# Routing two expert layers inside the attention of a four-layer gated transformer kernel

## The chip, the cores and the metric

The kernel runs on one core of a Trainium2 chip. Its time is the device time of one execution, in microseconds (us). The engines are PE (TensorE), DVE (VectorE), ACT (ScalarE), POOL (GpSimd) and SP (SyncE); each runs its own instructions in order and they wait for each other on semaphores. POOL also issues the indirect transfers (gather and scatter by an index per row), SP the plain ones.

## The reference

64 sequences of 64 tokens, 128 features: 4096 tokens. Four layers, each a cross-attention and an expert network, both added to x behind a gate. What matters here are the expert networks of the second and fourth layer (layers 1 and 3 in the code, which counts from 0). Both send each token to one expert of eight:

```python
# layer 1 (top 1, sigmoid gate, one shared expert); layer 3 (top 1, bias on the logits)
logits = xf @ router              # [4096, 8]; layer 3: + gate_b
top1   = argmax(logits, axis=-1)
# layer 1: input of the chosen expert is x * sigmoid(logits[top1]); width 352, silu(x w1) * (x w3) @ w2
#          out = shared(x) + chosen(x * gate)
# layer 3: out = relu(x @ w1[e].T + b1[e]) @ w2[e].T + b2[e] for e = top1; width 512
x = x + tanh(g_xattn[i]) * attention_i(layernorm(x), ctx)
x = x + tanh(g_ffn[i])   * experts_i(layernorm(x))
```

## The kernel before

The tokens lie as 32 tiles (NT) of 128 tokens, in 8 groups (NG) of four tiles (GT). x stays in SBUF for the whole kernel. All engines pass through the same stages: first layer norm, attention 0, experts 0, attention 1, experts 1, and so on.

**Attention 1 and 3** (`a13_pe`, `a13_act`, `a13_dve`, `a13_pool`, lines 675 to 989) are one software pipeline, unrolled over u = 0 to NT+5. In step u each engine does, in this order: PE the output matmul of tile u-4 (L702), the scores of tile u (L715), the turning of the probabilities of tile u-2 (L727), the projections of tile u+2 (L684, L685, L688) and the head sums of u-2 (L738); DVE the update of x for tile u-4 (L866), the row maximum and centring of tile u (L878, L884; in layer 3 first L873, which adds the position bias) and the sum and reciprocal of tile u-1 (L894, L903; in layer 3 L898 between them); POOL the scaling of the probabilities of tile u-2 (L951), the expansion of the keys of tile u+1 (L943), and the bias product of u+1 (L933, layer 3) or the biased rows (L958, layer 1). Once in four steps there is a layer norm of a finished group of tiles: statistics on DVE (L274, L279) in steps u = 7, 11, ...; a Newton iteration of 16 small operations on POOL (L304 to L968) in steps 8, 12, ...; normalisation on ACT (L826) and turning on PE (L749), evicted by ACT (L397), in steps 9, 13, .... The result is kept by token (`xn_sb` in layer 1, `slab1` in layer 3) and by feature (`xt_sb`).

**Routing** (`route_pe`, `route_act`, `route_dve`) starts when the last group of `xt_sb` is there. Group by group the router matmul (L1470) gives logits with the expert on the partition, ACT evicts them (L1503, L1500), PE turns them (L1453), DVE copies them (L1592). Then DVE goes through the maximum, the one-hot choice, and PE counts with two matmuls (L1480, L1481) how many tokens before this one chose each expert. `slots` (L1554 to L1585) makes of it, in 34 linked operations, how many blocks of 256 rows (BW) each expert fills, which expert each of the 24 blocks (NB) belongs to (`wrow_sb`), and each token's row in the sorted table (`slot_sb`): experts lie one behind the other, each rounded up to whole blocks. In layer 1 the rows are then multiplied by the gate (`scale_rows`, L1913).

**Dispatch and blocks.** POOL (`blocks_pool`) waits for the slots, gathers the weights of the first four blocks (L1934), scatters the 32 tiles' rows to the DRAM table `slots_x` (L1950), then gathers the further weights as blocks finish. In layer 1, PE, ACT and DVE meanwhile compute the shared expert (L2045, L2048, L2111, L2148, L2058). SP (`blocks_sync`) waits until all rows are scattered, loads four blocks ahead (L1996) and stores finished ones to `slots_y` (L2003); table addresses come from the loop counter. PE turns a block (L1725), multiplies (layer 3 L1735, L1768, L1772; layer 1 L1748, L1768). When all 24 are stored, POOL gathers each token's row back (L1966) and DVE adds it to x (L1897).

## Time and profile before

| what | value |
|---|---|
| median of 3 runs | 2595.84 us (2593.14 to 2596.96) |
| the profiled execution's own time | 2590.47 us |
| its span, first to last instruction | 2588.5 us |
| mean granted TensorE clock | 0.834 of 2.4 GHz |
| PE busy, DVE, ACT, POOL | 69%, 51%, 32%, 38% of the span |
| attention 1, then routing 1, shared expert 1, blocks 1 | 810 to 1066, to 1113, to 1204, to 1304 us |
| attention 3, then routing 3, scatter 3, blocks 3 | about 2060 to 2346, to 2389, to 2440, to 2542 us |

Times in the profile are microseconds from the first instruction. A row names the line of the kernel, the engine, the operation, what it writes and reads. In brackets stands how long the engine was idle before it and what released it. "PEclk" is the granted TensorE clock as a share of full speed.

### The profile page before, as it was taken

The page shows a single profiled execution, that of the slowest core. Times are in us where ns is not written, and L with a number is a line of the kernel's source. Part 1 is how long each engine was busy: PE and PEld are TensorE (multiplying, and loading weights), DVE is VectorE, ACT ScalarE, POOL GpSimd, SP SyncE. Part 2 cuts the span into 40 slices and gives each one's busy share as a digit, 9 for nine tenths or more (in the row PEclk, how much of TensorE's full clock was granted, in tenths as well). Part 3 has the DMA queues.
Part 4 walks back from the last instruction along what each step waited for, and adds up shares of the span by engine and source line. Part 5 has one row for each costly group of instructions (what it writes and reads, how often), then busy time and mean ns, then how long its engine had stood idle before and what let it go on. Part 6 is the DMA issues. An engine that isn't in the chain of part 4 may idle for free.

```text
span 2588.5 us, 46505 instructions
## 1 busy us (share of the span) xinstructions
PE 1783.6 (69%) x16482; PEld 1199.8 (46%) x16482; DVE 1309.4 (51%) x3012; ACT 820.1 (32%) x1362; POOL 986.1 (38%) x1572
## 2 busy tenths in 40 slices
PE   3999998902804666568944899975888666664392
PEld 2878887301803454235832334432555444441292
DVE  6766665030155556143487355553666577762011
ACT  1222222400302545211212777751222144441131
POOL 0444444045173555150240244550111376651524
PEclk9999999955956888589976899986999878775696
DMA  4000000011562000031623677731000000000363
GB/s 175 2 0 0 0 0 2 0 63 62 161 47 22 2 1 1 1 118 52 194 94 109 239 301 290 289 153 37 1 0 0 0 1 1 1 1 14 98 206 98
DMA packets 87638, 183.63 MB, mean 71 GB/s; under 512 B 24144, under 2 KB 68304, under 8 KB 82640
## 3 DMA queue, kind: packets, MB, share of 16 engines
q1 hardware_dynamic: 69952, 127.68, 13.6%
q0 software_dynamic: 17408, 53.84, 8.4%
q8 instruction: 82, 1.34, 0.2%
q14 instruction: 52, 0.43, 0.1%
q10 hardware_dynamic: 144, 0.33, 0.0%
HBM read 157.18 MB, written 24.64 MB: 70 GB/s over the span
## 4 chain that ended last, share of the span: by engine, by line
PE 35%; issue 21%; DVE 17%; POOL 16%; ACT 6%; DMA 4%; POOLq 1%; SPq 0%; DVEq 0%; ACTq 0%
PE ps L1768 4%; PE ps L1735 3%; PE ps L1748 2%; POOL slots_x L1945 2%; ACT slab L1239 2%; POOL arena L951 2%; POOL slab L1961 2%; DMA arena<-fac_d 2%; PE ps L1470 2%; PE ps L727 2%; PE ps L1154 2%; DVE stats_sb L274 1%; PE ps L526 1%; PE ps L448 1%; PE ps L467 1%
## 5 line engine op out<-in xcount | busy, mean ns | idle before, releaser
L392 PE MATMUL ps<-const_sb,xns_sb 128*128 128x128 f32 x192 | 48.3, 371 | 218.1 <-POOLq L1983 176.6
L1239 ACT ACTIVATE slab<-slab,const_sb 128x2560 f32<-128x2560 f32 x64 | 155.2, 2427 | 41.6 <-DMA arena<-fac_d 41.5
L951 POOL TENSOR_TENSOR arena<-arena,rs_sb 128x1024 f32<-128x1024 f32 x64 | 121.6, 1900 | 119.2 <-DVE rs_sb L903 119.2
L727 PE MATMUL ps<-const_sb,arena 128*128 128x128 f32 x512 | 95.0, 346 | 102.3 <-POOL arena L951 102.3
L1154 PE MATMUL ps<-slab,arena 128*32 128x320 f32 x2048 | 161.4, 459 | 4.3 <-ACT slab L1239 4.2
L1934 POOL DMA_INDIRECT slab<-in_experts,wrow_sb x48 | 47.0, 980 | 287.1 <-PE ps L1768 118.3
L1814 ACT ACTIVATE arena<-ps,slab 128x256 f32<-128x256 f32 x160 | 67.2, 471 | 272.9 <-PE ps L1735 271.6
L2111 ACT ACTIVATE arena<-ps 128x512 f32<-128x512 f32 (+1 forms) x104 | 62.1, 597 | 275.4 <-PE ps L2048 275.4
L2058 PEld LDWEIGHTS ps<-slab,arena 128*128 128x128 f32 (+1 forms) x832 | 104.7, 191 | 78.7 <-DVE arena L2148 44.4
L392 PEld LDWEIGHTS ps<-const_sb,xns_sb 128*128 128x128 f32 x192 | 28.8, 180 | 235.3 <-POOLq L1983 106.1
L1725 PE MATMUL ps<-const_sb,arena 128*128 128x128 f32 x128 | 25.2, 283 | 163.3 <-DMA arena<-slots_x 102.0
L727 PEld LDWEIGHTS ps<-const_sb,arena 128*128 128x128 f32 x512 | 76.1, 179 | 133.0 <-issue 133.0
L2058 PE MATMUL ps<-slab,arena 128*128 128x128 f32 (+1 forms) x832 | 109.5, 278 | 33.2 <-DVE arena L2148 33.2
L807 ACT ACTIVATE arena<-ps 128x1024 f32<-128x1024 f32 x64 | 65.6, 1025 | 201.4 <-PE ps L727 201.4
L397 ACT ACTIVATE xt_sb<-ps 128x512 f32<-128x512 f32 (+3 forms) x88 | 42.1, 479 | 270.0 <-PE ps L392 259.3
L2148 DVE TENSOR_TENSOR arena<-arena,ps 128x512 f32<-128x512 f32 (+1 forms) x104 | 70.7, 686 | 109.9 <-ACT arena L2111 108.3
L2045 PE MATMUL ps<-xt_sb,slab 128*128 (+3 forms) x208 | 110.4, 613 | 21.6 <-DVE arena L2148 21.6
L1768 PE MATMUL ps<-slab,arena 128*128 128x128 f32 (+1 forms) x928 | 120.4, 275 | 0.0
L328 POOL TENSOR_TENSOR shift_sb<-rstd_sb 128x4 f32<-128x4 f32 x96 | 21.1, 220 | 259.4 <-DVE rstd_sb L298 251.9
L1768 PEld LDWEIGHTS ps<-slab,arena 128*128 128x128 f32 (+1 forms) x928 | 116.6, 191 | 3.8
L2048 PE MATMUL ps<-xt_sb,slab 128*128 (+3 forms) x208 | 107.8, 600 | 0.0
L1154 PEld LDWEIGHTS ps<-slab,arena 128*32 128x32 f32 x2048 | 63.1, 115 | 89.6 <-issue 41.5
(271 smaller groups left out, 4578.6 us busy)
## 6 DMA issues: line engine op xcount, KB each, us to landing
slab<-pos_d SPq DMA_DIRECT2D x32, 2560.0 KB
slab<-in_experts POOLq DMA_DIRECT2D x16, 578.0 KB, 4.2
arena<-slots_x SPq DMA_DIRECT2D x64, 128.0 KB
slots_y<-slab SPq DMA_DIRECT2D x64, 128.0 KB, 2.7
slots_x<-zeros_sb SPq DMA_DIRECT2D x1, 3072.0 KB, 27.6
slab<-in_wa SPq DMA_DIRECT2D x1, 2304.0 KB, 14.1
ctx_sb<-in_ctx_t SPq DMA_DIRECT2D x1, 2048.0 KB, 19.3
xn_sb<-in_mask SPq DMA_DIRECT2D x1, 2048.0 KB, 11.2
```

The costliest lines, as they stand in the source:

```text
L392: i = pe.transpose(out_ps[:, u * P:(u + 1) * P], xns_sb[:, u * D:(u + 1) * D], ident)
L727: i = pe.transpose(PTB[:, c * P:(c + 1) * P], ex[t % 3][:, c * P:(c + 1) * P], ident)
L951: pool.tensor_tensor(e, e, rs_sb[:, (2 + t % 2) * H:(3 + t % 2) * H].unsqueeze(2).broadcast_to([P, H, S]), ALU.mult).then_inc(sem["probs_r ...
L1154: i = pe.matmul(GATHERED[2 * kind + s][32 * a:32 * a + 32, :], kvw[u % 2][:, at:at + 32], hat[u % 3][:, h * NK * S:(h + 1) * NK * S], star ...
L1239: act.activation(h, h, ACT.Abs, scale=PLACE_SCALE, bias=const("minus_key")).then_inc(sem["distances_ready"], 1)
L1735: i = pe.matmul(bank(2 + 2 * (k % 2) + c // 2)[:, c % 2 * BW:(c % 2 + 1) * BW], view(wblk[k], WX3, "w1")[:, c * P:(c + 1) * P], xbt[k % 2] ...
L1768: i = pe.matmul(out_u, hid3[q % 2][0:w, c * BW + u * P:c * BW + (u + 1) * P], w2[0:w, c * D:(c + 1) * D], start=c == 0, stop=L == 1 and c ...
L1814: i = act.activation(hid3[k % 2][:, c * BW:(c + 1) * BW], bank(2 + 2 * (k % 2) + c // 2)[:, c % 2 * BW:(c % 2 + 1) * BW], ACT.Relu, bias=v ...
L2045: i = pe.matmul(a[0:w, :], w_of(f, "w1")[:, e * fw + c0_:e * fw + c0_ + w], rhs, start=True, stop=True)
L2048: i = pe.matmul(b[0:w, :], w_of(f, "w3")[:, e * fw + c0_:e * fw + c0_ + w], rhs, start=True, stop=True)
L2058: i = pe.matmul(yb[:, u * P:(u + 1) * P], hid_of[(e % f.sets) * nc_ + c][0:w, u * P:(u + 1) * P], w_of(f, "w2")[0:w, (e * nc_ + c) * D:(e ...
L2148: dve.tensor_tensor(hid_of[(e % f.sets) * nc_ + c][0:w, :], gate[j % 2][0:w, :], b[0:w, :], ALU.mult).then_inc(sem["hidden_gated_ready"], 1)
```

## The change

Only layers 1 and 3 change; layers 0 and 2 route as before, under new counts.

- Routing goes into the attention pipeline (`stream_pe`, `stream_dve`, `stream_act`, `stream_pool`), group by group. In steps u = 11, 15, ...: PE multiplies the group's four tiles by the router with the token on the partition (layer 3 adds the bias by a fifth matmul); DVE finds maximum and one-hot choice in five linked operations. In steps 12, 16, ...: PE counts places in five matmuls, two of them with constant weights that include the running count `chosen_sum`; DVE makes the group's `slot_sb` in three operations; POOL adds the group to `chosen_sum` in three. In layer 1 the gate is exp on ACT, add on POOL, reciprocal on DVE, and ACT scales the four tiles in steps 14, 18, ....
- POOL scatters one tile per step, from step 13 (layer 3) or 16 (layer 1) on, to `regions`: a new DRAM table with 4096 rows for each expert and 6144 beyond (38912 rows). The place of a token needs no knowledge of later tokens.
- After the attention `table_pe` and `table_dve` make, in 22 linked operations, the expert (`wrow_sb`) and the first row (`start_sb`) of each of the 24 blocks. `slots` and `scale_rows` go.
- SP reads a block's first row from `start_sb` into a register with a `value_load` for each load and each store, 48 a layer; results are stored over the block's own rows in `regions`, and gathered back from there. The loop over blocks is unrolled.
- SP fills `regions` with zeros at the start, behind the 6144 rows of `slots_x`.
- PE waits for the shared expert's and router's weights (`w1_loaded`) at the start of attention 1. The pipelines run more steps (POOL to NT+15). DVE waits for the scores of tile u ahead of the routing operations of step u.

```diff
+        def stream_pe(pe, L, u):
+            g = group_at(u, 11)
+            if g is not None:
...
+                for k in range(GT):
+                    t = g * GT + k
+                    i = pe.matmul(LOGITS[:, k * E:(k + 1) * E], xt_sb[:, t * P:(t + 1) * P], router, start=L == 1,
+                                  stop=L == 1 or k == GT - 1)
+                i.then_inc(sem["logits_turned"], 1)
+            g = group_at(u, 12)
+            if g is not None:
+                pe.wait_ge(sem["mask_ready"], MASK0[L] + g + 1)
+                pe.wait_ge(sem["carry_steps"], CARRY[L] + 3 * g + 1)
+                oh = choice_of(g)
+                pe.matmul(PLACES, const("before"), oh, start=True, stop=False)
+                for k in range(1, GT):
+                    pe.matmul(PLACES[:, k * E:], const("ones"), oh[:, 0:(GT - k) * E], start=False, stop=False)
+                pe.matmul(PLACES, const("ones"), chosen_sum.unsqueeze(1).broadcast_to([P, GT, E]), start=False,
+                          stop=True).then_inc(sem["prefix_ready"], 1)
...
+        def stream_pool(pool, L, u):
...
+            g = group_at(u, 12)
+            if g is not None:
+                pool.wait_ge(sem["mask_ready"], MASK0[L] + g + 1)
+                if L == 1:
+                    pool.wait_ge(sem["gates_ready"], 3 * g + 1)
+                    pool.tensor_scalar(best, best, 3.0e38, 1.0, ALU.min, ALU.add).then_inc(sem["gates_ready"], 1)
+                pool.tensor_tensor(chosen_pairs, oh[:, 0:2 * E], oh[:, 2 * E:], ALU.add).then_inc(sem["carry_steps"], 1)
+                pool.tensor_tensor(chosen_four, chosen_pairs[:, 0:E], chosen_pairs[:, E:], ALU.add).then_inc(
+                    sem["carry_steps"], 1)
+                pool.wait_ge(sem["prefix_ready"], PREFIX0[L] + g + 1)
+                pool.tensor_tensor(chosen_sum, chosen_sum, chosen_four, ALU.add).then_inc(sem["carry_steps"], 1)
+            for k in range(GT):
+                g = group_at(u, (16 if L == 1 else 13) + k)
...
+                pool.indirect_dma_start(regions, at_rows(slot_sb[:, t:t + 1]), slab1[:, t * D:(t + 1) * D],
+                                        None).then_inc(sem["rows_scattered"], 16)
...
@@ a13_pool @@
-                for u in range(NT + 5):
+                for u in range(NT + 16):
...
                     if group_at(u, 8) is not None:
                         newton(pool, group_at(u, 8))
+                    stream_pool(pool, L, u)
...
@@ a13_dve @@
+                    if u < NT:
+                        dve.wait_ge(sem["scores_ready"], n("scores_ready", u + 1))
+                    stream_dve(dve, L, u)
                     if u < NT:
                         centre(dve, u)
...
@@ blocks_sync @@
+            def block_at(b):
+                return sp.value_load(start_sb[0:1, b:b + 1], min_val=0, max_val=E * REGION + (NB - 1) * BW)
+            def found_step(b, k):
+                if b < NB:
+                    sp.wait_ge(sem["block_turned"], b + (n0 - 3))
+                    sp.dma_start(xblk[k].rearrange("p (u d) -> p u d", d=D), found_rows(regions, b)).then_inc(
+                        sem[f"rows_loaded_{k}"], 16)
+                if b >= 4:
+                    sp.wait_ge(sem["block_copied"], b - 4 + (n0 + 1))
+                    sp.dma_start(found_rows(regions, b - 4), sums_of[L][:, (b - 4) * BW:(b - 3) * BW].rearrange(
+                        "p (u d) -> p u d", d=D)).then_inc(sem["sums_stored"], 16)
...
+            sp.wait_ge(sem["slots_zeroed"], 16)
+            sp.dma_start(regions.rearrange("(n p) d -> p n d", p=P),
+                         zeros_sb[:].unsqueeze(1).broadcast_to([P, (E * REGION + NB * BW) // P, D])).then_inc(
+                sem["slots_zeroed"], 16)
```

## Rows read from the trace of the kernel before

**Rows 1.** Busy time by stage: routing 1, attention 3, scatter 3

```profile
core 0: us, PE busy (x) PEld busy (x) DVE busy (x) ACT busy (x) POOL busy (x), PEclk, DMA share, GB/s
1066.00:1113.00 47.00, 24.31 (x56) 7.34 (x56) 17.46 (x54) 8.09 (x13) 4.05 (x3) 0.54 0.08 25
...
2090.00:2346.00 256.00, 158.40 (x1768) 113.70 (x1764) 171.53 (x270) 109.77 (x238) 159.71 (x212) 0.77 0.01 1
...
2389.00:2440.00 51.00, 1.09 (x4) 0.61 (x4) 0.65 (x3) 0.00 (x0) 34.93 (x36) 0.50 0.30 98
```

**Rows 2.** Timeline, end of routing 3 and start of blocks 3

```profile
2346.50 1.87 PE L1470 MATMUL ps<-xt_sb,slab 128*8 128x512 f32 x2 [0.84 <-ACT xt_sb L397]
...
2389.34 1.05 POOL L1934 DMA_INDIRECT slab<-in_experts,wrow_sb  x1 [46.65 <-DVE slot_sb L1585]
...
2433.97 0.97 POOL L1950 DMA_INDIRECT slots_x<-slab,slot_sb  x1 [0.30 <-issue]
2436.23 3.60 SPq L1996 DMA_DIRECT2D arena<-slots_x  x5
...
2440.09 3.20 PE L1735 MATMUL ps<-arena,slab 128*128 128x256 f32 x8 [0.42 <-issue]
```

**Rows 3.** DMA issues by line: size and median time to landing

```profile
slab<-in_experts,wrow_sb POOLq DMA_INDIRECT x48, 5.2
```

**Rows 4.** Timeline, single prices: PE matmuls at both clock levels, small operations

```profile
940.68 0.66 PE L702 MATMUL ps<-arena 128*64 128x128 f32 x8 [0.49 <-issue]
...
965.67 1.12 PE L702 MATMUL ps<-arena 128*64 128x128 f32 x8
...
1104.63 0.35 DVE L1574 TENSOR_REDUCE arena<-arena 128x24 f32<-128x192 f32 x1
...
1105.23 0.18 DVE L1576 TENSOR_TENSOR arena<-arena,const_sb 128x24 f32<-128x24 f32 x1
```

**Rows 5.** Timeline, routing 1 and the start of the shared expert

```profile
1066.15 1.86 PE L1470 MATMUL ps<-xt_sb,slab 128*8 128x512 f32 x2 [0.84 <-ACT xt_sb L397]
...
1110.43 1.87 POOL L1934 DMA_INDIRECT slab<-in_experts,wrow_sb  x1 [0.31 <-DVE slab L1913]
...
1112.52 0.68 DVE L2148 TENSOR_TENSOR arena<-arena,ps 128x512 f32<-128x512 f32 x1
```

**Rows 6.** Timeline of DVE, the update of x: three steps of attention 3

```profile
2221.55 0.35 DVE L866 SCALAR_TENSOR_TENSOR x_sb<-ps,gain_sb,x_sb 128x128 f32<-128x128 f32 x1 [1.77 <-PE ps L715]
...
2239.76 0.35 DVE L866 SCALAR_TENSOR_TENSOR x_sb<-ps,gain_sb,x_sb 128x128 f32<-128x128 f32 x1 [6.35 <-PE ps L715]
2245.60 0.35 DVE L866 SCALAR_TENSOR_TENSOR x_sb<-ps,gain_sb,x_sb 128x128 f32<-128x128 f32 x1
```

**Rows 7.** Timeline, POOL's Newton iteration in the same steps, with the reciprocal

```profile
2218.54 1.90 POOL L951 TENSOR_TENSOR arena<-arena,rs_sb 128x1024 f32<-128x1024 f32 x1 [1.08 <-DVE rs_sb L903]
...
2223.39 0.19 POOL L304 TENSOR_SCALAR newt_sb<-moments_sb 128x4 f32<-128x4 f32 x1
...
2227.22 0.25 DVE L903 RECIPROCAL rs_sb<-rs_sb 128x16 f32<-128x16 f32 x1 [0.17 <-DVE rs_sb L898]
...
2228.17 1.90 POOL L951 TENSOR_TENSOR arena<-arena,rs_sb 128x1024 f32<-128x1024 f32 x1
```

**Rows 8.** The same in attention 1

```profile
946.74 1.90 POOL L951 TENSOR_TENSOR arena<-arena,rs_sb 128x1024 f32<-128x1024 f32 x1 [1.20 <-DVE rs_sb L903]
...
949.90 0.35 DVE L866 SCALAR_TENSOR_TENSOR x_sb<-ps,gain_sb,xb_sb 128x128 f32<-128x128 f32 x1 [1.92 <-PE ps L715]
...
955.75 1.90 POOL L951 TENSOR_TENSOR arena<-arena,rs_sb 128x1024 f32<-128x1024 f32 x1
```

**Rows 9.** Timeline of SP, the load of one block of layer 3

```profile
2448.82 0.38 SPq L1996 DMA_DIRECT2D arena<-slots_x  x1
```

**Rows 10.** Busy time in two stretches of the first layer norm

```profile
25.00:30.00 5.00, 1.12 (x4) 0.72 (x4) 4.25 (x24) 0.60 (x1) 0.00 (x0) 1.00 1.15 348
35.00:40.00 5.00, 1.12 (x4) 0.72 (x4) 4.24 (x24) 0.60 (x1) 0.00 (x0) 1.00 0.00 0
```

## What the change should do to the time, predicted before it was run

> **What bounds the kernel now.** I read the page first (no engine busy over 69% of the span), then the chain of waits, then the busy time by stage. The stages follow one another, so each has to be read by itself. In routing 1 and in the 51 us of scatter 3 TensorE runs at a granted clock of 0.54 and 0.50, the lower level, with 24 and 1 us of work [rows 1]: nothing there is bound by an engine's work, it is a chain across engines, and then POOL issuing transfers. Attention 3 is bound by hand-overs too: PE 158, DVE 172, POOL 160 of 256 us [rows 1].
>
> **What the ends gain.** *Layer 3.* From the first router matmul at 2346.50, routing ends with POOL's first weight gather at 2389.34; 36 transfers follow, the last issued at 2433.97, a pitch of (2433.97 - 2389.34)/35 = 1.28 us. SP's loads come at 2436.23, 1.3 us after the last issue ends, and the first expert matmul 3.9 us later at 2440.09 [rows 2]. The change leaves, behind the same last group of `xt_sb`: logits of one group, 4 matmuls and the bias, two instructions each. Eight instructions cost 1.12 us at the lower level and 0.66 at the higher [rows 4]; I take the lower since PE has idled: 1.3. Five choice operations at 0.18 plus a step to the next, 0.22: 1.1. Five counting matmuls: 1.4. Three more operations 0.65, hand-overs between engines 0.5. So slots are there at 2346.5 + 5.0 = 2351.5. Then POOL has five scatters left, not four: in step 40 it counts group 7 before it may issue the last tile of group 6. 5 x 1.28 = 6.4: 2357.9. Beside it the table: the count and a small matmul 0.7, and 22 operations, 18 at 0.21 and four at 0.39 (192 columns, 0.35 [rows 4], and the step): 5.3, ready at 2357.5, hidden. SP starts at 2357.9 + 1.3 = 2359.2, reads a register (0.5, below), and the matmul follows 3.9 later: 2363.5. The weights, issued at 2357.9, land 5.2 later [rows 3], at 2363.1; level with the rows, and the four gathers share the DMA engines, so some us may be added. Gain 2440.1 - 2363.5 = **76.6**.
>
> *Layer 1.* Here the scatter lies under the shared expert, so only the chain counts: DVE's first gated product comes at 1112.52 after the slots and the scaling [rows 5]. New: 1066.15 + 1.1 + 1.1 + 1.4 + 0.65 + 0.5 = 1070.9, then count 0.4 and the table 5.3: 1076.6. The shared expert starts 1112.5 - 1076.6 = **35.9** earlier. The eight scatters still left then take 10 us under 91 us of shared expert.
>
> **What the attention pays.** Steps go in fours. In the step before the Newton iteration PE gets the logits (0.7, higher level) and DVE five operations (1.1), 1.8 together. DVE has 1.77 us of idle time behind it in attention 3 [rows 6] and 1.92 in attention 1 [rows 8]: DVE and PE absorb it. But POOL's scaling, which waits for that DVE's reciprocal (2218.54 [rows 7]), starts 1.8 later, and from there to 2228.17 POOL works without a gap: scaling, keys, bias, 16 Newton operations from 2223.39 at 0.30 each, then the next scaling. The reciprocal that this next scaling needs is there at 2227.47, so POOL is already late by 0.7. In this stretch the change puts three counting operations (3 x 0.28, in line with the Newton ones: 0.85) and one scatter (1.28). The next scaling starts 1.8 + 0.85 + 1.28 = **3.9** later, and PE, ACT and DVE follow it. DVE and PE additions of that step (0.65, and 0.8 to 1.4) run beside POOL's and are shorter: no cost of their own. The other three scatters lie in steps where POOL waits for DVE; DVE idles 6.35 further on [rows 6], for PE. In attention 1 today's POOL waits in this stretch for biased rows (update at 949.90 [rows 8]), which hides part of the shift: 946.74 + 1.8 = 948.5, scaling, keys and biased rows 3.5, Newton 4.8, three counting operations and one for the gate 1.15, a scatter 1.28, so the next scaling at 959.2 instead of 955.75 [rows 8]: **3.4**. ACT's scaling of four tiles (1.65 by the same operation at L826) comes in a step in which ACT waits longer than that. Six groups pass inside the loop; the first has no scatter yet: 6 x 3.9 - 1.3 = 22.1 and 6 x 3.4 - 1.3 = 19.1, together **41.2**. Bounds: nothing, if POOL's wait hides it; and every added instruction in series, per group DVE 2, PE 2 to 3, POOL 6, near 10 us, 12 groups, 125 us. I take 41, by the walk through the steps.
>
> **A scatter's pitch is a choice.** A gather issued while DVE multiplied two SBUF operands took 1.87 us [rows 5] where it takes 0.97 otherwise [rows 2]. In the attention DVE's long operations read PSUM or one SBUF operand, so I take the plain pitch; stretched by 0.9, the eleven exposed scatters of the two layers would add 10 us. The Trainium skill (SBUF — State Buffer, Who interferes with whom) infers that a tensor_tensor, which has no two-port mode, does not delay descriptor generation, while the row shows 0.9 us; by that page the sum would be unchanged.
>
> **Register reads.** No row shows a read from SBUF into SP's registers. SP now does two per block, and its plain issue costs 0.38 [rows 9]. Below nothing is excluded: before, addresses came from a counter. From above: a block takes PE 4.2 us (102 us for 24), a read may be as dear as a short transfer with its wait, some 2.2 us. I take 0.5, near SP's own issue. Two are in series with the end of each layer's blocks, the first load (counted) and the last store: **+1.0** for both layers. The Trainium skill (Runtime: NRT & Kernel Launch, Instruction fetch mechanics) gives about 0.2 us for one register loaded from HBM; by that the term would be 0.4.
>
> **Zeros.** 38912 rows of 512 B are 19.9 MB. The last part of today's zeros flows at 348 GB/s [rows 10]: 57 us behind the first transfers, gone by 100 us, long before the first scatter into it (after 900). The layer norm does the same work in 5 us with DMA at 1.15 and at 0.00 [rows 10]: no cost. Blocks otherwise stay PE's: same matmuls, same 24 blocks, gathers back as before. The wait for `w1_loaded` ends near 810, as the first scores start: nothing.
>
> **Sum.** -76.6 - 35.9 + 41.2 + 1.0 = -70.3. Against the profiled execution 2590.5 that is 2520.2. The median of the runs, 2595.8, is 5.4 higher; on its scale **2525.5**. A measurement here tells 0.2%, 5 us.
>
> **Rivals.** *Forecast, 0.46*: 2526, own range 2508 to 2548.
> *The attention hides nearly all, 0.16*: POOL's additions meet waits that I think are elsewhere. For it: DVE idles 6 us in one step of four. Against: the Newton stretch has no gap. Left 10 of the 41: 2494.
> *The attention pays double, 0.24*: at 7 to 8 us a group, because a scatter beside DVE is stretched, because POOL in attention 3 goes from 160 busy us to some 200 of 280 and becomes the bound, and PE's clock, 0.77 now, sits at the lower level for longer. For it: three scatters in four have slack of one to eight us only. 2566, up to 2585.
> *The gain does not come, 0.04*: weights or the zeroed table hold up blocks; 2590.
> *Slower, 0.10*: the register reads bound the blocks. SP's step is two reads and two issues, 2T + 0.8 us, against 4.2. Above T = 1.7 SP is the bound; at T = 2.4 the 48 blocks lose 48 x 1.4 = 67 and the gain is gone; at T = 3, 2526 + 48 x 2.6 = 2651. For it: the reads are two per block, in line with waits, on one queue. Against: 2.4 us is more than a whole transfer takes.
>
> **Numbers.** Predicted 2526, the likeliest case. The range takes in the first two cases and nearly all of the third: 2490 to 2585. Faster: 0.46 + 0.16 + 0.24 + half of 0.04 = 0.88; within 0.2%: 0.02; slower 0.10.
>
> **What would show it.** First expert matmul of layer 3 some 17 us after the last group of `xt_sb`, not 94; DVE's first shared product 10 us after, not 46; attention 3 longer by 22 us and attention 1 by 19, with POOL's scaling after each Newton iteration waited for by PE; no scatter after step 44; PE's blocks still at 4.2 us each. Wrong, if the attentions grow by under 10 or over 70 together, or if in the blocks PE waits for rows loaded by SP.

## The result, and the profile after

The changed kernel takes 2564.7 us (median of 4 runs, 2562.4 to 2571.1), beside 2596.4 of the kernel before on the same chip: 0.9878 of it, 95% interval 0.9858 to 0.9899. It is 31.7 us faster, where 70.3 were forecast. The profiled execution took 2565.6 us with a span of 2563.8, 24.7 shorter than the one of before.

**The end of layer 3** after the change, as a timeline (start, length, engine, line; in brackets the idle time before it and its releaser), beside [rows 2]:

```profile
2384.81 0.60 PE L704 MATMUL ps<-rows_sb,const_sb 1*128 1x32 f32 x2 [0.84 <-ACT xt_sb L401]
...
2391.47 0.16 DVE L752 CAST slot_sb<-ps 128x4 int32<-128x4 f32 x1
...
2396.82 0.96 POOL L811 DMA_INDIRECT regions<-slab,slot_sb  x1 [0.30 <-issue]
...
2398.08 0.97 POOL L2075 DMA_INDIRECT slab<-in_experts,wrow_sb  x1 [0.30 <-issue]
...
2400.07 8.11 SPq L2136 DMA_DIRECT2D arena<-regions  x5
...
2406.40 0.66 PE L1876 MATMUL ps<-const_sb,arena 128*128 128x128 f32 x2 [14.48 <-DMA arena<-regions]
...
2409.75 0.69 PE L1876 MATMUL ps<-const_sb,arena 128*128 128x128 f32 x2 [2.69 <-DMA arena<-regions]
2410.23 3.69 PE L1886 MATMUL ps<-arena,slab 128*128 128x256 f32 x8
```

From the first router matmul to the first expert matmul it took 93.6 us (2346.50 to 2440.09 [rows 2]); it takes 25.4 (2384.81 to 2410.23). The routing behind the attention is gone, and of the 36 transfers in a row nine are left (five scatters and four gathers), as meant: 68.2 us gained.

**The start of the shared expert of layer 1**, beside [rows 5], the same view:

```profile
1103.86 1.85 PE L709 MATMUL ps<-slab,xt_sb 128*128 128x8 f32 x8 [0.84 <-ACT xt_sb L401]
...
1115.61 0.18 DVE L855 CAST wrow_sb<-arena 128x24 int32<-128x24 f32 x1
1115.69 0.68 DVE L2306 TENSOR_TENSOR arena<-arena,ps 128x512 f32<-128x512 f32 x1
```

11.8 us where it took 46.4: 34.5 gained. But both chains start later, 1103.86 for 1066.15 and 2384.81 for 2346.50: the attentions in front of them have grown. That is where the gain went, and in layer 1 all of it: DVE's first shared product comes at 1115.69 where it came at 1112.52.

**One group of attention 1** after the change, POOL and its neighbours around a Newton iteration (timeline again, beside [rows 8]):

```profile
961.37 1.89 POOL L1141 TENSOR_TENSOR arena<-arena,rs_sb 128x1024 f32<-128x1024 f32 x1 [2.71 <-ACT arena L976]
...
969.64 0.23 POOL L1158 TENSOR_SCALAR newt_sb<-newt_sb 128x4 f32<-128x4 f32 x1
...
969.95 0.24 POOL L787 TENSOR_SCALAR m_sb<-m_sb 128x4 f32<-128x4 f32 x1
...
970.98 0.20 POOL L796 TENSOR_TENSOR arena<-arena 128x8 f32<-128x8 f32 x1 [0.20 <-POOL arena L791]
...
971.75 1.08 POOL L811 DMA_INDIRECT regions<-slab,slot_sb  x1 [0.58 <-POOL arena L796]
...
972.86 1.92 POOL L1141 TENSOR_TENSOR arena<-arena,rs_sb 128x1024 f32<-128x1024 f32 x1
...
974.93 1.94 PE L910 MATMUL ps<-const_sb,arena 128*128 128x128 f32 x8 [5.28 <-POOL arena L1141]
```

Between the end of the Newton iteration (L1158 at 969.87) and the next scaling lie the gate, three counting operations and a scatter, 3.0 us with the hand-overs, and PE waits 5.28 us for that scaling. Before the change the scaling followed the iteration at once (955.75).

**Busy time of attention 1**, from its first to its last update of x (stretch, length, busy time and instructions of PE, PEld, DVE, ACT, POOL, then PEclk, DMA share, GB/s), first the kernel before, then after:

```profile
834.00:1056.00 222.00, 147.14 (x1740) 106.36 (x1740) 125.33 (x203) 110.98 (x229) 119.68 (x200) 0.82 0.01 1
```

```profile
838.00:1091.00 253.00, 172.99 (x1851) 128.44 (x1851) 134.91 (x255) 118.77 (x258) 144.20 (x243) 0.74 0.02 6
2099.00:2371.00 272.00, 180.82 (x1862) 135.46 (x1862) 188.13 (x307) 106.82 (x229) 183.79 (x237) 0.75 0.02 7
```

Beside the row before, attention 1 has 24.5 us more work for POOL, 9.6 for DVE and 25.9 for PE: its 111 more matmuls and, besides, the lower level of the clock for longer (0.74 for 0.82). The last row is attention 3 after the change, beside [rows 1].

**Where the 24.7 us come from**, by the landmarks of the two traces:

| part | before, us | after, us | difference | forecast |
|---|---|---|---|---|
| up to the first update of x in attention 1 | 833.9 | 837.6 | +3.6 | 0 |
| attention 1, first to last update | 221.5 | 253.1 | +31.6 | +19.1 |
| its last update to the first router matmul | 10.7 | 13.1 | +2.4 | 0 |
| router matmul to the first shared product | 46.4 | 11.8 | -34.5 | -35.9 |
| from there to the first update in attention 3 | 978.8 | 983.2 | +4.4 | +0.5 |
| attention 3, first to last update | 244.5 | 271.9 | +27.4 | +22.1 |
| its last update to the first router matmul | 10.7 | 14.1 | +3.4 | 0 |
| router matmul to the first expert matmul of layer 3 | 93.6 | 25.4 | -68.2 | -76.6 |
| from there to the last gather back | 142.6 | 144.8 | +2.2 | +0.5 |
| the last gather to the end | 5.8 | 8.8 | +3.0 | 0 |

The forecast was missed by 45.6 us on this scale: 17.8 in the two attentions, 5.8 in the stretches right behind them, 9.8 at the two ends, 3.0 in the last row, and 9.2 in the three rows that were forecast at 0 to 0.5 and lie before attention 1, between the layers and in the last blocks. The longest of these three holds attention 2, which no kernel here changes; that row is 978.8 and 987.7 us in two profiles of the kernel before and 982.3 to 993.9 in the changed ones, so its 4.4 us are not read.

The 3.0 us of the last row are no spread: it is 5.8 and 5.9 us in the two profiles of the kernel before, and 8.8 in all sixteen of changed kernels. What ends last there is POOL's closing DRAIN (one row of the instructions by line: shortest, median and longest in ns, then first and last start in us; first before, then after):

```profile
L120 POOLq DRAIN  x1: 19279/19279/19279, 2568.7 to 2568.7; - x1
```

```profile
L121 POOLq DRAIN  x1: 22547/22547/22547, 2541.0 to 2541.0; - x1
```

Before the change it ended as the last store of the output landed; after the change it ends 3 us behind that. Why it got longer is open.

"Length" of an attention below is always from its first to its last update of x, from the timeline. In the three profiles that leave the steps of both attentions as the change made them (the changed kernel, and ln_tail and zero_late below) it was 250.9 to 253.1 us in attention 1 and 270.6 to 275.1 in attention 3, so differences under 3 us in attention 1 and under 5 in attention 3 are not read by themselves.

### The profile page after: what moved, and what is told of

Its sections match the earlier page's. It is cut to its first block, busy times and chain, and to the rows that moved or that the text cites. A ratio compares the mean times of both kernels' runs of the same rounds, so it can differ in the third digit from the quotient of the medians.

```text
span 2563.8 us, 47318 instructions
## 1 busy us (share of the span) xinstructions
PE 1806.5 (70%) x16686; PEld 1251.6 (49%) x16686; DVE 1325.5 (52%) x3090; ACT 818.8 (32%) x1384; POOL 999.5 (39%) x1630
## 4 chain that ended last, share of the span: by engine, by line
PE 34%; issue 20%; POOL 17%; DVE 16%; ACT 6%; DMA 5%; SPq 1%; POOLq 1%; DVEq 0%; ACTq 0%
PE ps L1919 4%; PE ps L1886 3%; PE ps L1899 2%; POOL slots_x L2086 2%; DMA arena<-fac_d 2%; ACT slab L1430 2%; PE ps L910 2%; POOL arena L1141 2%; POOL slab L2097 2%; PE ps L530 1%; PE ps L452 1%; DVE stats_sb L278 1%; PE ps L471 1%; PE ps L500 1%; PE ps L2216 1%
## 5 line engine op out<-in xcount | busy, mean ns | idle before, releaser
L910 PE MATMUL ps<-const_sb,arena 128*128 128x128 f32 x512 | 101.8, 364 | 111.7 <-POOL arena L1141 111.7
L1345 PE MATMUL ps<-slab,arena 128*32 128x320 f32 x2048 | 154.3, 443 | 4.3 <-ACT slab L1430 4.2
L910 PEld LDWEIGHTS ps<-const_sb,arena 128*128 128x128 f32 x512 | 81.5, 189 | 143.6 <-issue 143.6
L1876 PE MATMUL ps<-const_sb,arena 128*128 128x128 f32 x128 | 25.8, 287 | 121.3 <-DMA arena<-slots_x 102.2
## 6 DMA issues: line engine op xcount, KB each, us to landing
ctx_sb<-in_ctx_t SPq DMA_DIRECT2D x1, 2048.0 KB, 19.1
```

The lines of the kernel that those rows point to most:

```text
L910: i = pe.transpose(PTB[:, c * P:(c + 1) * P], ex[t % 3][:, c * P:(c + 1) * P], ident)
L1345: i = pe.matmul(GATHERED[2 * kind + s][32 * a:32 * a + 32, :], kvw[u % 2][:, at:at + 32], hat[u % 3][:, h * NK * S:(h + 1) * NK * S], star ...
```

## The experiments

All ratios are to the kernel before, each with its 95% interval; the changed kernel has 0.9878.

### Taking POOL's part away from the Newton iteration

**scatters_behind**: all scatters behind the loop.

```diff
-            for k in range(GT):
-                g = group_at(u, (16 if L == 1 else 13) + k)
+            for t in range(NT if u == NT + 15 else 0):
```

> All 32 row scatters of layers 1 and 3 are issued behind the attention's last step instead of inside it; counting and choosing stay where they are. Measured by the time from the first to the last update of x in an attention (after the change 253.1 us in attention 1 and 271.9 in attention 3; before it 221.5 and 244.5). Theory A (my prediction's walk: POOL is late behind each Newton iteration, and one scatter in four lies there): six or seven scatters of 1.3 us leave the path, so each attention gets 8 to 9 us shorter. Rival B (every step that holds a scatter pays for it): 28 scatters of 1.1 to 1.3 us, each attention 25 to 30 us shorter, and nearly the whole growth is theirs. Rival C (the growth is what PE and DVE got in front of the scores): under 4 us shorter. The tail pays in every case: 27 more scatters behind the slots of the last group, 27 x 1.28 = 35 us more at the end of layer 3 and little at the end of layer 1, so the whole is slower than the changed kernel by 35 less what the attentions give: near +18 by A, 0 or below by B, +30 by C.

Measured: 0.9971 (0.9958 to 0.9984), lengths 244.0 and 266.1: 9.1 and 5.8 shorter. That is theory A's 8 to 9 in attention 1, and between A and C in attention 3; rival B falls. The whole is 24 us slower than the changed kernel, between A's 18 and C's 30, since all 32 scatters are now at the end: from the router matmul to the first expert matmul of layer 3 it is 59.9 us, 34.5 more. In attention 3 the scatters cost 5.8 us inside and these 34.5 at the end, so spreading them is a good trade. By the walk of the prediction five scatters stand behind a Newton iteration in each attention, 6.4 us: close in attention 3, too little in attention 1.

**pool_order**: POOL's counting two steps later, the scatters in pairs; in layer 1 the gate's operations on POOL, DVE and ACT go one step later with it.

```diff
-            g = group_at(u, 12)
+            g = group_at(u, 14)      # three counting operations; the gate goes to 13
...
-                g = group_at(u, (16 if L == 1 else 13) + k)
+                g = group_at(u, (18 if L == 1 else 14) + k // 2)
```

> POOL's part of the routing leaves the step of the Newton iteration and the step after it: the three counting operations go two steps later, and the four scatters of a group go two by two into the two steps in whose wait for DVE POOL is idle (2.7 and 5.0 us in attention 3). PE's and DVE's parts stay. Theory A (POOL behind the Newton iteration sets the growth): 0.85 + 1.28 us with hand-overs, near 3 us a group, leave the path in six groups: each attention 15 to 18 us shorter (253.1 and 271.9 now), the whole 30 to 36 faster. Rival C (PE's logits and counting in front of the scores and DVE's eight operations in front of the centring are in series): each attention at most 6 us shorter, the whole under 12 faster. In between, both have a part, and the difference is A's.

Measured: 0.9761 (0.9745 to 0.9778), median 2535.1, 30 us under the changed kernel. Lengths 230.8 and 260.2: 22.3 and 11.7 shorter. The same attentions ran 234.0 and 259.9 in hold_weights below, so 19 to 22 and 12. Its trace around a Newton iteration:

```profile
963.51 0.23 POOL L1161 TENSOR_SCALAR newt_sb<-newt_sb 128x4 f32<-128x4 f32 x1
963.71 1.89 POOL L1144 TENSOR_TENSOR arena<-arena,rs_sb 128x1024 f32<-128x1024 f32 x1
...
965.75 1.18 PE L913 MATMUL ps<-const_sb,arena 128*128 128x128 f32 x8 [4.19 <-POOL arena L1144]
```

The scaling follows the iteration at once again, and nearly all of POOL's added work lies in its waits (140.7 us busy in attention 1, where the changed kernel has 144.2 and the kernel before 119.7). Order alone, with nothing left out, was worth as much as the change itself.

**count_moved, n_scatter_off, n1_scatter_off**: the parts one by one, from the changed kernel. count_moved has the lags of counting of pool_order and the old ones of the scatters; the other two:

```diff
-                g = group_at(u, (16 if L == 1 else 13) + k)
+                g = group_at(u, ((17, 18, 18, 19) if L == 1 else (13, 14, 15, 15))[k])   # n_scatter_off
+                g = group_at(u, ((16, 18, 18, 19) if L == 1 else (14, 14, 15, 16))[k])   # n1_scatter_off
```

In n_scatter_off the scatter of the Newton iteration's step goes one step later in layer 1, and the next one with it; in layer 3 it goes one step earlier. In n1_scatter_off only the scatter of the step behind moves, by one step.

> Half of the kernel pool_order: POOL's three counting operations go two steps later (and the gate operation one), but the scatters stay one to a step, one of them in the step of the Newton iteration. With scatters and counting both moved, attention 1 ran 230.8 us from the first to the last update of x and attention 3 260.2; with both in their old steps 253.1 and 271.8; with all scatters taken out of the attention and the counting in its old step 244.1 and 266.0. If the two add (counting is 1.2 to 1.8 us with its hand-overs in front of each late scaling, a scatter 1.3), this one lies between: 238 to 243 in attention 1 and 264 to 267 in attention 3, the whole near 2549. If the scatter alone is what matters once the counting is gone, it is near 231 and 260.

> The changed kernel with the scatter of the Newton iteration's step moved two steps later (lags 17, 18, 18, 19 in layer 1, 13, 14, 15, 15 in layer 3); one scatter is left in the step behind it, the counting stays. The prediction's walk (this scatter alone is on the path, 1.28 us in six or five groups): both attentions 6 to 8 us shorter, 253.1 to 246 and 271.8 to 265. Rival (what is saved there is waited for one step later, since POOL has no gap in the next step either): under 4 us.

> The changed kernel with the scatter of the step behind the Newton iteration's moved one step later (lags 16, 18, 18, 19 and 14, 14, 15, 16); the one in the Newton step and the counting stay. By the prediction's walk that step has room and nothing changes, within 2 us. Rival (POOL has no gap for two steps behind each Newton iteration: the next scaling followed at once in attention 1 before the change, at 959.03, and after 0.54 us in attention 3): 1.28 us in six groups, 5 to 8 us shorter in attention 1, and 0.7 us a group, 3 to 5, in attention 3.

| kernel | attention 1 | attention 3 | ratio |
|---|---|---|---|
| changed kernel | 253.1 | 271.9 | 0.9878 |
| count_moved | 245.5 | 267.5 | 0.9837 (0.9822 to 0.9852) |
| n_scatter_off | 247.1 | 267.9 | 0.9843 (0.9825 to 0.9861) |
| n1_scatter_off | 251.1 | 274.5 | 0.9884 (0.9866 to 0.9902) |
| pool_order | 230.8 | 260.2 | 0.9761 |

In attention 1 the scatter of the Newton step is on the path and the next step's is not told from nothing: the walk of the prediction had that right, and the rival, that POOL's tight step behind it pays 5 to 8 us too, falls. In attention 3 the single steps (4.4 and 4.0 us) are within the spread; only both together (11.7) are not.

In attention 1 the three parts give 7.6, 6.0 and 2.0 us alone, 15.6 in sum, and 22.3 together (19 in hold_weights). Something may step in between. The granted clock of that attention goes with it: 0.73 in count_moved, 0.75 in n_scatter_off, 0.79 in pool_order. The wait of PE for POOL above (5.28 us) is followed by matmuls at the lower level (L910, 1.94 us; at the higher level 1.06), which would lengthen the next wait. That the clock carries the surplus is argued from these rows, and no run separates it. Against its carrying all: the two profiles of the kernel before had 0.82 and 0.79 in this attention, and it was only 1.2 us longer in the second. What makes these 4 to 7 us is open.

### PE's and DVE's part: place in the queue and PSUM bank

**apart** (on top of pool_order):

```diff
-        LOGITS = bank(2, 256, 256 + GT * E)
-        PLACES = bank(3, 256, 256 + GT * E)
+        LOGITS = bank(7, 256, 256 + GT * E)
+        PLACES = bank(7, 288, 288 + GT * E)
+        # BELOW, RANKED, FIRST: in SBUF
...
-                    stream_pe(pe, L, u)
                     if u < NT:
                         scores(pe, u)
+                    stream_pe(pe, L, u)      # counting one step later; heads() waits for DVE's reads
...
                     if u < NT:
                         centre(dve, u)
+                    stream_dve(dve, L, u, 0)     # what reads bank 7
                     if 0 <= u - 1 < NT:
                         sums(dve, u - 1)
...
+                    stream_dve(dve, L, u, 1)     # the rest, behind ln_dve
```

The edit changes several things at once: the PSUM bank, PE's order (behind the scores), DVE's place (behind the centring, and in part behind the statistics), PE's counting one step later, and SBUF in place of PSUM for DVE's own scratch. No run moves the bank alone.

> On top of pool_order: logits and places lie in columns 256 to 319 of PSUM bank 7 (where the heads are summed) instead of banks 2 and 3 (where the scores are), so PE makes them behind the scores, while it waits for POOL's scaling; DVE reads them in two operations and one behind its centring, keeps the rest in SBUF, and does five operations at the end of its step, behind the statistics. What is left in front of PE and DVE is 0.6 us of DVE a group. Theory C (these were in series: logits 1.1, choice 1.1, counting 1.6, slots 0.65 us a group, in part hidden): the rest of the growth goes, attention 1 from 230.8 to 223 to 226 us and attention 3 from 260.2 to 248 to 252, and 2.5 to 3 us go from each tail; the whole 20 to 25 us faster than pool_order (0.976), that is 0.967. Rival (they were hidden by PE's wait for POOL, and attention 3's growth comes from POOL's and TensorE's clock): within 3 us of pool_order in each attention, only the tails' 5 to 6 us come.

Measured: 0.9754 (0.9739 to 0.9769), no better than pool_order; 230.7 and 262.8 us. DVE's operations grouped by line and form, in attention 3 (busy us and mean ns, idle before):

```profile
L745 DVE SCALAR_TENSOR_TENSOR arena<-arena,const_sb 128x32 f32<-128x32 f32 x8 | 19.0, 2371 | 0.3
...
L747 DVE TENSOR_TENSOR comb_sb<-const_sb,arena 128x32 f32<-128x32 f32 x8 | 2.1, 262 | 0.3
```

An operation of 0.20 us takes 2.4 on average. One of them in the timeline:

```profile
2214.13 1.91 POOL L1154 TENSOR_TENSOR arena<-arena,rs_sb 128x1024 f32<-128x1024 f32 x1
...
2214.63 4.33 DVE L745 SCALAR_TENSOR_TENSOR arena<-arena,const_sb 128x32 f32<-128x32 f32 x1
...
2215.99 1.05 POOL L1146 TENSOR_TENSOR arena<-arena,const_sb 128x512 f32<-128x512 f32 x1
...
2217.00 1.90 POOL L1136 TENSOR_TENSOR arena<-const_sb,xn_sb 128x1024 f32<-128x1024 f32 x1
...
2219.60 0.35 DVE L1064 SCALAR_TENSOR_TENSOR x_sb<-ps,gain_sb,x_sb 128x128 f32<-128x128 f32 x1 [0.19 <-DVE comb_sb L747]
```

It begins under POOL's scaling and ends at 2218.96, as the third POOL operation in a row ends (2218.90).

**apart2** gives that operation back its PSUM operand, in front of the row sums; **apart3** does all five choosing operations there, on bank 7:

```diff
+        BELOW = bank(7, 320, 320 + GT * E)       # both
+        RANKED = bank(7, 352, 352 + GT * E)      # apart3 alone
+        FIRST = bank(7, 384, 384 + GT)
```

> The kernel apart with one operation put back on PSUM: the ranking (scalar_tensor_tensor, 128x32) reads its first operand from PSUM bank 7 and is done in front of the row sums, instead of reading two SBUF tiles at the end of DVE's step. In apart that operation, 0.20 us in the changed kernel with PSUM operands, took 8.5 us for 8 in attention 1 and 19.0 for 8 in attention 3 (4.33 in the one looked at, from 2214.63 until POOL's chain of tensor_tensors ended at 2218.9), and DVE's next update waited behind it. Theory H (a DVE operation of this kind with SBUF operands is held while POOL works, and here it was on the path): 0.20 us each again, attention 3 down from 262.9 to 248 to 254 us, attention 1 from 230.7 to 224 to 227, the whole 14 to 20 us faster than apart (0.9754), that is 0.968 to 0.970. Rival (DVE's wait there was covered by PE's and POOL's): the operation is short again and both attentions stay within 3 us of apart.

> As apart, but all five choosing operations read or write PSUM bank 7 and are done between DVE's centring and its row sums; only the last two of the slots are left at the end of the step. In apart2 the hold had not gone but moved: the next operation with two SBUF operands, the tensor_tensor is_equal at the end of the step, took 16.8 us for 8 in attention 3 (3.87 in the one looked at, 2211.51 to 2215.4, as POOL's chain ended), 0.19 in the changed kernel. Theory H, again: with no such operation left behind the sums, nothing of the choosing is held, 5 operations cost 1.15 us a group in front of the sums; attention 3 down from 262.4 to 250 to 256 us, attention 1 near 226 to 229, the whole 6 to 12 us faster than apart2 (0.9705), that is 0.966 to 0.968. Rival (the held time was covered, the rest of attention 3's growth is POOL's own work, 183 us busy against 157 before the change): attention 3 within 3 us of 262.

apart2: 0.9705 (0.9690 to 0.9719), 228.1 and 262.3 us. In attention 3 the hold had moved to the next operation that reads two SBUF tiles, which the same view shows:

```profile
L748 DVE TENSOR_TENSOR comb_sb<-const_sb,arena 128x32 f32<-128x32 f32 x8 | 16.8, 2098 | 0.3
...
L743 DVE SCALAR_TENSOR_TENSOR arena<-ps,const_sb 128x32 f32<-128x32 f32 x8 | 1.5, 191 | 0.3
```

apart3: 0.9685 (0.9672 to 0.9699), median 2516.1; 227.4 and 251.9 us. Nothing of the choosing is held (the same view):

```profile
L745 DVE SCALAR_TENSOR_TENSOR ps<-ps,const_sb 128x32 f32<-128x32 f32 x8 | 1.6, 199 | 0.3
...
L747 DVE TENSOR_TENSOR comb_sb<-const_sb,ps 128x32 f32<-128x32 f32 x8 | 1.5, 187 | 0.3
```

So attention 3 had 8.3 us (260.2 to 251.9) in PE's and DVE's part, attention 1 between 3 and 7 (230.8 and 234.0 to 227.4). Once the hold was out of the way theory C came out in attention 3 (it had 248 to 252) and fell a little short in attention 1 (223 to 226). The 5.9 and 7.4 us that are left over the kernel before no run takes apart.

### A held operation that costs nothing

**plus_tt** and **no_plus**: in attention 3 of the changed kernel another DVE operation is held, the 128x16 addition of 1 to the row sums. plus_tt does it by another instruction; no_plus leaves it out, so that its output is another (DVE by line, attention 3; then one in the timeline):

```profile
L1084 DVE TENSOR_SCALAR rs_sb<-rs_sb 128x16 f32<-128x16 f32 x32 | 20.2, 632 | 1.1
```

```profile
2249.51 3.65 DVE L1084 TENSOR_SCALAR rs_sb<-rs_sb 128x16 f32<-128x16 f32 x1
...
2251.23 1.90 POOL L1123 TENSOR_TENSOR arena<-const_sb,xn_sb 128x1024 f32<-128x1024 f32 x1
...
2254.34 1.92 POOL L1141 TENSOR_TENSOR arena<-arena,rs_sb 128x1024 f32<-128x1024 f32 x1
```

```diff
-                    dve.tensor_scalar(total, total, 1.0, None, ALU.add).then_inc(sem["sum_plus_one"], 1)
+                    dve.tensor_tensor(total, total, const("ones")[:, 0:H], ALU.add).then_inc(sem["sum_plus_one"], 1)   # plus_tt
+                    # no_plus: neither
```

> In attention 3 the addition of 1 to the row sums is done as a tensor_tensor with a tile of ones instead of a tensor_scalar. In the trace after the change this 128x16 tensor_scalar takes 0.175 us 27 times and up to 3.65 us in the others, ending as POOL's tensor_tensor chain ends: 20.2 us for 32, 14.6 over the plain length; before the change 10.6 us, 5.0 over. Theory D (the held operation is on the path): attention 3 gets 10 to 14 us shorter, the whole 0.4 to 0.5% faster. Rival (POOL's next scaling starts only behind POOL's own queue, so DVE's wait is hidden): the operation takes 0.2 us each time and the attention's length does not change, within 2 us.

> The changed kernel without the addition of 1 to the row sums of attention 3 (the softmax is left without its extra term, so the output is another). plus_tt did not test theory D: its tensor_tensor with two SBUF operands was held as the tensor_scalar was (17.8 us for 32 against 20.2). Here the operation is gone, 32 x 0.175 = 5.6 us of DVE with a hand-over of 0.17 each, and 14.6 us of holding. Theory D (the held time is on the path): attention 3 down from 271.8 to 255 to 260 us. Rival (POOL's own queue ends later than the hold): 32 x 0.35 = 11 us at most, and less where DVE is not what is waited for: 264 to 269.

plus_tt: 0.9891 (0.9875 to 0.9908), attention 3 275.5 us. Its operation was held too, 17.8 us for 32, since it reads two SBUF tiles; so it did not test the theory. no_plus did: 0.9881 (0.9866 to 0.9897), attention 3 272.0 us, nothing gained that can be told, where theory D had 12 to 17 us and the rival 3 to 8. The rows say why: POOL, which needs the result, is in its own queue until 2254.34, 0.75 us after the reciprocal behind the held operation ends (2253.59). The same hold was on the path in apart, where it stood in front of DVE's next update of x.

### The tail, the zeros, the weights, and an execution's own spread

**ln_tail**: `stream_dve` behind `ln_dve` in the steps after the last scores. **zero_late**: the transfer of the zeros behind the load of `ws1`. **hold_weights** (on pool_order) and **apart2_hold** (on apart2):

```diff
             for b in range(4):
+                if L == 3 and b == 2:
+                    pool.wait_ge(sem["block_turned"], n0 + 1)
                 gather_weights(b)
```

**before_again**: no edit. **best**: apart3 with the held weights.

> Behind the last step of scores, DVE takes the statistics of group 7 before the choice of group 6 instead of behind it. Now the statistics start 2.6 us after the last update of x ends in attention 1 (1091.07 to 1093.68) and 3.5 in attention 3 (2371.09 to 2374.64), where it was 0.17 before the change. Expected: the last xt group comes 2.4 us sooner in attention 1 and 3.4 in attention 3, the whole 5 to 6 us (0.2%) faster; nothing, if something else than DVE holds the Newton iteration of group 7 there.

Measured: 0.9866 (0.9849 to 0.9882). From the last update of x to the table (L855) it is 22.5 and 23.4 us where the changed kernel has 24.9 and 26.5: 2.4 and 3.1 gained, as expected. In the whole it cannot be told from 0.9878.

> The 19 MB of zeros are written at the start of attention 1 instead of at the start of the kernel; otherwise the changed kernel. In the trace after the change the second and third update of x in attention 0 come 1.6 and 1.9 us later than before, while the zeros flow, and attention 0 lasts 373.3 us between its first and last update against 369.8. Theory Z (the zeros slow something there, code or transfers): attention 0 back at 370, the whole 2 to 4 us faster; attention 1 then shows what they cost there, if anything. Rival (an execution's own spread, as two more kernels with the early zeros ran attention 0 in 371.3): no difference that can be told.

Measured: 0.9867 (0.9848 to 0.9887), not told apart either. But attention 0 lasted 368.4 us, and 369.9 and 369.7 in the two profiles of the kernel before; in the fifteen others, with the early zeros, 370.3 to 373.4, 371.8 in the mean. By that the early zeros cost about 2 us there. They flow through attention 0's first steps (DMA share 0.98 from 30 to 60 us and 1.04 from 60 to 100); what they slow is open.

> On top of pool_order: in layer 3 the third and fourth weight gathers wait until the first block's rows are turned. After the change the first rows are turned 6.3 us after SP issues their load (2400.07 to 2406.40) and the second block's 8.5 us after, where before the change the first two were turned 2.4 us after the first issue; and from the first turned block to the last matmul the blocks take 5 us longer than before. Theory E (rows queue behind 2.3 MB of weights issued just ahead): the first turn comes 2 to 4 us sooner after the issue, and the end of layer 3 by as much, unless weights 3 and 4 then come late themselves. Rival (the rows are late because SP reads a register in front of each load, 1.2 us from load to load): no change.

> apart2 and hold_weights together: in hold_weights the first expert matmul of layer 3 came 7.6 us after SP issued the first load (2372.70 to 2380.28) where in pool_order it came 9.7 after (2371.35 to 2381.04), and the third block's rows were there 4 us sooner. Expected: as apart2 and another 3 to 5 us, 0.0015, faster. Rival: the held weights come late themselves, no gain.

hold_weights: 0.9743 (0.9728 to 0.9758); first expert matmul 7.6 us after the first load is issued, where pool_order has 9.7. apart2_hold: 0.9712 (0.9693 to 0.9731), where apart2 has 0.9705; there it is 8.4 us for 9.7. The first turn of hold_weights still comes 6.1 us after the issue (2372.70 to 2378.76), with two weight gathers ahead; what comes sooner is the second block's rows, for which the first expert matmul waits too. So theory E's gain at the first turn did not come, and 1 to 2 us came at the second. In the whole the gain, if any, is under what can be told.

> The kernel before, unchanged, in another profiled execution. In its first profile attention 0 took 369.8 us between its first and last update of x and attention 2 283.9; in the fourteen profiles of changed kernels, which do the same work there, 368.5 to 373.5 and 284.6 to 294.5. If the spread is an execution's own, this one differs from its first by up to 3 and up to 10 us; if the change costs something there, it comes within 1 us of 369.8 and 283.9.

Measured: 1.0002 (0.9989 to 1.0015). Attention 2, which no kernel here changes, took 290.5 us, where the first profile had 283.9; the others have 284.5 to 294.5. That is an execution's own. Attentions 0, 1 and 3 took 369.7, 222.7 and 245.9, all within 1.4 us of the first profile.

> apart3 with the third and fourth weight gathers of layer 3 held until the first block is turned. apart3 ran at 0.9685 of the kernel before. Held weights brought 2 to 3 us from the table to the last weight gather on top of pool_order (100.5 to 97.6 us) and 0.8 on top of apart2 (99.6 to 98.8). Expected: 0.9675 to 0.968 if the gain is one, 0.9685 if those were an execution's spread.

Measured: 2511.9 us, 0.9684 (0.9670 to 0.9697), lengths 227.1 and 250.9: the same as apart3. Both are 3.2% faster than the kernel before and 2% faster than the changed kernel. In attention 1 of best (busy time, columns as above):

```profile
833.00:1060.00 227.00, 163.21 (x1857) 120.89 (x1850) 134.08 (x256) 119.24 (x261) 140.73 (x240) 0.80 0.02 6
```

POOL, DVE and PE have about as many instructions there as in the changed kernel (240, 256 and 1857, beside 243, 255 and 1851), in 26 us less.

## Why the prediction was wrong

The sign and most of the mechanisms were right, the size was not: 70.3 forecast, 31.7 measured (24.7 in the two profiled executions). By its own steps:

**The step that failed is "what the attention pays"**: 41.2 us, 22.1 in attention 3 and 19.1 in attention 1. It measured 59.0 between the updates of x (31.6 and 27.4) and 64.8 with the tails behind them. It failed in three terms.

- *POOL behind the Newton iteration.* The walk put 0.85 + 1.28 us a group there in attention 3, 6 x 2.13 - 1.3 = 11.5, and 12 came off in pool_order: right. In attention 1 it put 1.15 + 1.28, that is 13.3, and 19 to 22 came off. The stretch itself is 3.0 us, not 2.4, since each operation waits for the last one's hand-over (0.20 before L796, 0.58 before the scatter); six times that, less a scatter, is 16.7. The 2 to 6 us beyond are open; the clock was at the lower level for longer.
- *"DVE and PE absorb it", "no cost of their own".* The prediction charged 1.8 us a group to this, 10.8 in attention 3 and some 6 in attention 1. What is left of the growth when POOL's part is gone is 27.4 - 11.7 = 15.7 and 31.6 - 22.3 = 9.3. PE makes the logits and the counts in front of the scores, in the scores' PSUM banks, while DVE waits. With PE's part behind the scores in bank 7, and the choosing behind the centring, 8 us of attention 3 and 3 to 7 of attention 1 went (apart3). The other 7.4 and 5.9 stay unexplained.
- *The tails.* The prediction put the logits of the last group there, but not DVE's choice of group 6 in front of the statistics of group 7:

```profile
2370.74 0.35 DVE L1052 SCALAR_TENSOR_TENSOR x_sb<-ps,gain_sb,x_sb 128x128 f32<-128x128 f32 x1 [1.53 <-PE ps L885]
...
2373.00 0.19 DVE L738 TENSOR_REDUCE m_sb<-ps 128x4 f32<-128x32 f32 x1 [1.91 <-PE ps L709]
...
2374.64 0.87 DVE L278 BATCH_NORM_STATS2 stats_sb<-x_sb 128x6 f32<-128x128 f32 x4 [0.53 <-DVE comb_sb L743]
```

The statistics start 3.5 us behind the update's end. The tails grew by 5.8 us in both layers together, 5.5 of which ln_tail gave back.

**The end of layer 3**: 68.2 us gained, not 76.6. Slots after 6.8 us, not 5.0 (the bias and the logits took 0.53 + 1.88 us at the lower level, where 1.3 was set). From POOL's last scatter to SP's first load 2.3 us, where 1.3 and the read of 0.5 were set. From that load to the first expert matmul 10.2 us, where 3.9 was set: the largest miss here, 6.3. The prediction named it ("the four gathers share the DMA engines, so some us may be added") and set it at nothing. Two weight gathers are issued 2.0 and 0.7 us ahead of the first load and two more behind it, while before the change they were 45 us ahead. Holding the last two back gave 1 to 2 us of it (hold_weights, apart2_hold); that the first two make the rest is argued, no run takes them away. **The end of layer 1**: 34.5 for 35.9, right.

**Register reads**: 0.5 us was set. SP's first four loads start 1.18 us apart:

```profile
2400.07 0.41 SPq L2136 DMA_DIRECT2D arena<-regions  x1
...
2401.28 1.56 SPq L2136 DMA_DIRECT2D arena<-regions  x2
...
2403.60 0.37 SPq L2136 DMA_DIRECT2D arena<-regions  x1
```

Before the change three loads took 1.41 us, a pitch of 0.51; so a read adds 0.67 us in a row of them. In the blocks the gap from a store to the next load grew from 0.28 to 0.76 us, and PE's blocks still follow each other in 4.17 us (L1886 at 2427.53 and 2431.70). The rival with chance 0.10, SP as the bound from 1.7 us a read, was far off. The Trainium skill (Runtime: NRT & Kernel Launch, Instruction fetch mechanics), by which the term would be 0.4, has its figure for HBM; from SBUF these rows show three times as much (0.67).

**The scatter's pitch** stayed the plain one, 1.03 us each inside attention 3 (23.6 us for 23), so the added 10 us of the stretched case did not come. (The 0.97 us that the prediction sets beside the stretched gather is the row of a scatter; the weight gathers of that trace take 0.94 in the median.) **The zeros** were set at nothing and cost about 2 us. The wait for `w1_loaded` cost nothing: PE went from the projections to the first scores without a gap. **POOL's closing DRAIN**, 3.0 us, was in no term.

**The rivals.** "The attention hides nearly all" fell, with 59 us of growth. "The attention pays double" gave 2566, measured 2564.7. That is luck: it had some 82 us for the attentions, which cost 59, or 65 with the tails, and the ends brought 10 us less than it took from the forecast. Of its three reasons one holds in part: the clock sits lower in attention 1 (0.74 for 0.82). The scatters were not stretched, and POOL did not become the bound (184 of 272 us busy in attention 3), since the same work in another order takes 12 us less. More of the chance belonged there: a walk through one group counts only the waits that it looks at, and here nearly all that it left out added.

## What to carry to other kernels

When work is put into a pipelined loop, its place in each engine's queue matters more than its amount: nearly the same instructions made the two attentions 59 us longer in one order and 13 (5.9 and 7.4, apart3) in another. Find for each engine the step in which it works without a gap and the step in which it waits, and put new work only into the second. Work that need not stand in line with the main chain goes behind it on every engine; here that came with scratch in a PSUM bank of its own, and what the bank alone is worth was not tried. An operation that looks held up in a trace is worth fixing only where the engine behind it is the one waited for: here 15 us of it on the sums cost nothing, and 15 us in front of the update (apart2) cost 10 (262.3 to 251.9).

## What the runs showed of the hardware

Some DVE operations are held while POOL works on SBUF, by what they read. Held: tensor_scalar 128x16 in place (0.175 us, up to 3.65), scalar_tensor_tensor and tensor_tensor with two SBUF operands (0.19 us, up to 4.33 in apart and 3.88 in apart2; 0.17 and up to 3.68 in plus_tt). Not held, under the same POOL operations: the same two with a PSUM operand (0.18 to 0.20 in every case; of the sixteen tensor_tensors of L743 in the changed kernel ten begin while POOL works), reductions and reciprocals of SBUF tiles. The Trainium skill (SBUF — State Buffer, Who interferes with whom) states this: a DVE instruction with two SBUF inputs contends with a GpSimd instruction that reads SBUF, one with at most one outside the two-port modes does not, and tensor_reduce never does. The runs agree for operations with two SBUF inputs, with a PSUM operand, and for tensor_reduce. The tensor_scalar has one SBUF input and was held too; that rule has room for it only in a two-port mode, and no run shows the mode. The rows of apart show how long a hold can last: over three POOL instructions that follow at once, 4.33 us, and not only over the one in flight.

With two weight gathers issued 1.9 to 2.0 and 0.6 to 0.7 us ahead of a load of 128 KB, it is 6.0 to 6.3 us from the load's issue to its use (changed kernel, pool_order, hold_weights), where it was 2.4 before the change (2436.23 to 2438.58), with the gathers 45 us back.

POOL's closing DRAIN ended 4.3 us behind the end of POOL's last gather in both profiles of the kernel before, and 7.6 us in all sixteen of changed kernels.
